# Causal attention of a mixture-of-experts layer rewritten: projections between the steps, ones beside the values, trimmed diagonals

**Profiler page.** One profiled execution on the slowest core, in us unless ns is written; L12 is line 12 of the kernel. 1 busy time (PEld: TensorE's weight loads), 2 busy tenths in 40 slices (PEclk: granted clock), 3 DMA queues, 4 the chain that ended last, 5 costly groups with the idle time before them and its releaser, 6 DMA issues. The chain is left out here.

```text
span 3539.0 us, 39369 instructions; the slowest of 8 cores (3505.0 to 3539.0 us)
## 1 busy us (share of the span) xinstructions
PE 2632.5 (74%) x14934; PEld 1371.2 (39%) x14934; DVE 648.6 (18%) x751; ACT 885.0 (25%) x1280; POOL 743.9 (21%) x717
## 2 busy tenths in 40 slices
PE   3876777677676016841849989999999999999970
PEld 2311221221121002310314456767666666666640
DVE  0334333333332016100000000000000000000017
ACT  1042344335333002300202211313132222222222
POOL 1212202220120016003000013333323333333312
PEclk9977877877787558975979999999999999999985
DMA  8699999999997984897981359214449126711128
GB/s 190 169 109 118 109 109 109 109 110 109 109 109 99 162 150 165 156 131 180 120 123 39 123 187 337 88 35 122 150 126 319 38 64 199 238 31 43 31 88 311
DMA packets 141428, 470.25 MB, mean 133 GB/s; under 512 B 46478, under 2 KB 47295, under 8 KB 104128
## 3 DMA queue, kind: packets, MB, share of 16 engines
q0 software_dynamic: 88400, 331.89, 54.5%
q1 hardware_dynamic: 52848, 135.85, 12.2%
HBM read 805.20 MB, written 224.92 MB: 291 GB/s over the span
## 5 line engine op out<-in xcount | busy, mean ns | idle before, releaser
L857 PE MATMUL p<-xT,ringA 128*128 128x256 bf16 x5888 | 651.9, 273 | 36.0 <-ACT h L907 24.9
L877 PE MATMUL p<-ringB,h 128*128 128x512 bf16 x2944 | 646.3, 379 | 0.0
L857 PEld LDWEIGHTS p<-xT,ringA 128*128 128x128 bf16 x5888 | 575.3, 98 | 113.8 <-issue 41.8
L907 ACT ACTIVATE h<-p,b1g 128x256 bf16<-128x256 f32 x736 | 344.4, 474 | 1023.1 <-PE p L857 1001.9
L395 ACT ACTIVATE et<-pS,cst 128x1024 bf16<-128x1024 f32 x320 | 373.9, 1204 | 538.1 <-PE pS L375 394.5
L877 PEld LDWEIGHTS p<-ringB,h 128*128 128x128 bf16 x2944 | 286.3, 98 | 332.0
L842 PE MATMUL p<-ringB,h 128*128 128x512 bf16 x1024 | 237.1, 395 | 193.3 <-DVE misc L1042 168.4
L789 POOL DMA_INDIRECT ringA<-wex,widx x184 | 183.7, 999 | 518.7 <-PE p L857 406.4
L789 POOL DMA_INDIRECT ringB<-wex,widx x184 | 183.3, 996 | 508.9 <-PE p L877 440.4
L842 PEld LDWEIGHTS p<-ringB,h 128*128 128x128 bf16 x1024 | 102.8, 101 | 325.8 <-issue 215.6
L819 PE MATMUL p<-xT,ringA 128*128 128x512 bf16 x1024 | 224.3, 382 | 5.9 <-ACT h L896 5.0
(11 more groups left out here) (151 smaller groups left out, 1854.6 us busy)
## 6 DMA issues: line engine op xcount, KB each, us to landing
wex<-wr POOLq DMA_DIRECT2D x32, 4096.0 KB, 322.0
hs<-misc SPq DMA_DIRECT2D x92, 256.0 KB
wsh<-wr POOLq DMA_DIRECT2D x4, 4096.0 KB, 95.1
xs<-zeros SPq DMA_DIRECT2D x23, 512.0 KB, 8.9
xT<-xs SPq DMA_DIRECT2D x23, 512.0 KB
xstage<-x SPq DMA_DIRECT2D x16, 512.0 KB, 3.5
xres<-x SPq DMA_DIRECT2D x16, 512.0 KB, 3.7
ringA<-wsh SPq DMA_DIRECT2D x8, 1024.0 KB, 88.0
```

The source lines that it names most:

```text
L857: mm = pe.matmul(p1[i % 3][:, 0:BT], wslot(c)[:, (oc % 4) * 1024 + k * 128:(oc % 4) * 1024 + k * 128 + 128], xbT[b % 2][:, k * BT:(k + 1) ...
L877: mm = pe.matmul(p2[v % 4][:, :], h[:, kc * BT + t * 128: kc * BT + t * 128 + 128], wslot(c)[:, k8 * 512:(k8 + 1) * 512], start=(kc == 0), ...
L907: act.activation(out=h[:, oc * BT:(oc + 1) * BT], in_=p1[i % 3][:, 0:BT], func=AF.Silu, bias=b1g[b % 2][:, oc:oc + 1]).then_inc(h_rdy, 1)
```

**Old kernel.**

- time, median of 3 runs: 3561.77 us (3558.22 to 3564.05)
- the profiled execution: 3540.53 us, span 3539.0 us (slowest core)
- TensorE matmul busy: 2632.5 us (74% of the span)
- VectorE, ScalarE, GpSimd busy: 648.6, 885.0, 743.9 us
- DMA: 470.25 MB, mean 133 GB/s
- GpSimd's DMA queue (casts, gathers): 331.89 MB, 54.5% of the 16 engines' span

**Task.**

```python
q, k, v = x @ Wq + bq, x @ Wk + bk, x @ Wv + bv      # 16 heads of 64
q, k = rope(q), rope(k)
scores = q @ k.T / sqrt(64) + where(causal, 0, -10000)
x = layernorm(x + softmax(scores) @ v @ Wo + bo)
gates = softmax(relu(x @ Wr1 + br1) @ Wr2 + br2)     # 8 experts
tg, ti = top_k(gates, 2); tg = softmax(tg / 2)
out = silu(x @ Ws1 + bs1) @ Ws2 + bs2                # shared expert, 1024 -> 4096 -> 1024
for e in range(8):                                   # routed experts, same sizes
    out += sum(tg * (ti == e)) * (silu(x @ We1[e] + be1[e]) @ We2[e] + be2[e])
x = layernorm(x + out)
```

**Patch.**

- Projection of pair j+1 is spread over the 40 steps of pair j (`fill`); pair 0 is projected in block A. Weights for q and k lie in the space of `ctx`.
- Each value tile holds, for a pair, 64 columns of head A, 64 ones, 64 of head B. One matmul a head with 128 of these columns gives values and sums, in place of one with 64 and one with a single column, which ran for the two heads on halves of the array. The norm matmuls and the 1-partition reciprocals are gone: VectorE copies values and sums out of PSUM and takes one reciprocal of 128 partitions.
- On diagonal tiles scores, exp and values leave out the columns that lie wholly ahead of the keys, and the mask matmul has 128 columns.
- Rotated keys of the two heads lie in separate tiles; scores still contract over 64 rows a head.
- x is loaded and cast to bf16 by four DMAs and transposed in bf16; the zeroing of `xs` and the load of the value bias stand behind the constants in SyncE's queue.
- The casts move: expert 0 from block A, 1 to 4 at the pairs 1, 3, 5 and 7, 5 in block C, 6, 7 and 8 in the block of the shared expert (7 and 8 behind the scatters). Three blocks no longer drain GpSimd at their end.

```diff
+    def proj_pe(pe, j, m):
+        i, k = m // 9, m % 9
+        if i < 8 and k < 8:
+            n = 8 * j + i
+            if k == 0:
+                if i == 0:
+                    pe.wait_ge(wqk_ld[j], 32)
+                if n >= 2:
+                    pe.wait_ge(t1_rdy, n - 1)
+            w = wqk[:, (2 * j + i % 2) * 1024 + k * 128:(2 * j + i % 2) * 1024 + (k + 1) * 128]
+            mm = pe.matmul(pP[n % 2][:, :], w, xbf[:, k * S + (i // 2) * 512: k * S + (i // 2) * 512 + 512],
+                           start=(k == 0), stop=(k == NCH - 1))
+            if k == NCH - 1:
+                mm.then_inc(pj_mm, 1)
+        elif k == 8 and (i > 0 or j >= 2):
+            swap_pe(pe, 8 * j + i - 1)
+    def swap_pe(pe, n):
+        pe.wait_ge(pj_ev, n + 1)
+        pe.matmul(pP[n % 2][:, :], prm[:, :], qk_sb[n % 4][:, :], start=True, stop=True).then_inc(rot_mm, 1)
+    def proj_dve(dve, j, m):
+        i, k = m // 9, m % 9
+        if i < 8 and k == 7:
+            n = 8 * j + i
+            if n >= 4:
+                dve.wait_ge(rope_c, n - 3)
+            dve.wait_ge(pj_mm, n + 1)
+            bias = (bq_sb, bk_sb)[i % 2]
+            dve.tensor_scalar_add(qk_sb[n % 4][:, :], pP[n % 2][:, :], bias[:, j:j + 1]).then_inc(pj_ev, 1)
+        elif k == 8 and (i > 0 or j >= 2):
+            swap_dve(dve, 8 * j + i - 1)
+    def swap_dve(dve, n):
+        g = (n % 8) // 2
+        if n >= 2:
+            dve.wait_ge(rope_rdy, n - 1)
+        dve.wait_ge(rot_mm, n + 1)
+        dve.tensor_tensor(t1f[n % 2][:, :], pP[n % 2][:, :], ropes[:, g * 512:(g + 1) * 512],
+                          ALU.mult).then_inc(t1_rdy, 1)
+    def rope_pool(pool, n):
+        j, i = n // 8, n % 8
+        g = i // 2
+        sl = slice(g * 512, (g + 1) * 512)
+        pool.wait_ge(pj_ev, n + 1)
+        if n >= 1:
+            pool.wait_ge(rope_rdy, n)
+        pool.tensor_tensor(tc[n % 2][:, :], qk_sb[n % 4][:, :], ropec[:, sl], ALU.mult).then_inc(rope_c, 1)
+        pool.wait_ge(t1_rdy, n + 1)
+        pool.wait_ge(rope_c, n + 1)
+        if i == 0 and j >= 2:
+            pool.wait_ge(sc_mm, STEPS * (j - 1))
+        if i % 2 == 0:
+            pool.tensor_tensor(qr[j % 2][:, sl], tc[n % 2][:, :], t1f[n % 2][:, :], ALU.add).then_inc(rope_rdy, 1)
+        else:
+            pool.tensor_tensor(kr[j % 2][0][0:64, sl], tc[n % 2][0:64, :], t1f[n % 2][0:64, :],
+                               ALU.add).then_inc(kr_half, 1)
+            pool.wait_ge(kr_half, 4 * j + i // 2 + 1)
+            pool.tensor_tensor(kr[j % 2][1][64:128, sl], tc[n % 2][64:128, :], t1f[n % 2][64:128, :],
+                               ALU.add).then_inc(rope_rdy, 1)
...
+                for g in range(4):
+                    pool.dma_start(out=xst[:, g * 4096:(g + 1) * 4096].rearrange("p (t d) -> p t d", t=4),
+                                   in_=d["x"][g * 512:(g + 1) * 512, :].rearrange("(t p) d -> p t d", p=128)
+                                   ).then_inc(x_ld[g], 16)
+                def wqk_load(j):
+                    for n, nm in enumerate(("wqr", "wkr")):
+                        pool.dma_start(out=wqk[:, (2 * j + n) * 1024:(2 * j + n + 1) * 1024],
+                                       in_=d[nm][j].rearrange("p k c -> p (k c)")).then_inc(wqk_ld[j], 16)
+                wqk_load(0)
                 for k in range(NCH):
                     pool.dma_start(out=wv_sb[:, k * D:(k + 1) * D],
                                    in_=d["wv"][k * 128:(k + 1) * 128, :]).then_inc(wv_ld, 16)
+                pool.memset(zeros[:, :], 0.0).then_inc(zero_rdy, 1)
+                pool.memset(ones_bb[:, :], 1.0)
+                for j in range(1, NCH):
+                    wqk_load(j)
+                cast_expert(pool, 0)
+                pool.wait_ge(xT_mm, NT)
+                pool.memset(vbuf.rearrange("p (n c) -> p n c", c=192)[:, :, 64:128], 1.0)
+                pool.wait_ge(const_ld, CONST_ALL)
+                for n in range(8):
+                    rope_pool(pool, n)
...
+                pe.wait_ge(xbf_rdy, NT)
+                for m in range(72):
+                    proj_pe(pe, 0, m)
...
+                    dve.tensor_tensor(
+                        bass.AP(vbuf, tt * VT + ng * 768, [[VW, 128], [192, 4], [128, 2], [1, 64]]),
+                        pV[gi % 3].rearrange("p (j h c) -> p j h c", j=4, h=2),
+                        bvb[:, ng * 512:(ng + 1) * 512].rearrange("p (j h c) -> p j h c", j=4, h=2),
+                        ALU.add).then_inc(v_rdy, 1)
...
+        def fill(a):
+            l = a % STEPS
+            return l + 8 * (1 + (l >= 4) + (l >= 12) + (l >= 24)) + 1
...
+                for j in range(1, NCH):
+                    if j % 2 == 1:
+                        cast_expert(pool, (j + 1) // 2)
+                    if j == 3:
...
+                def scores(s):
+                    j, w, kt = where(s)
+                    if kt == 0:
+                        pe.wait_ge(rope_rdy, 8 * j + 2 * (w + 1))
+                    if s >= 2:
+                        pe.wait_ge(exp_rdy, s - 1)
+                    c0 = max(0, kt * 128 - 512 * w)
+                    diag = kt >= 4 * w
+                    for h in range(2):
+                        mm = pe.matmul(pS[s % 2][:, 512 * h + c0:512 * h + 512],
+                                       kr[j % 2][h][64 * h:64 * h + 64, kt * 128:(kt + 1) * 128],
+                                       qr[j % 2][64 * h:64 * h + 64, 512 * w + c0:512 * w + 512],
+                                       start=True, stop=not diag)
+                    if diag:
+                        for h in range(2):
+                            mm = pe.matmul(pS[s % 2][:, 512 * h + c0:512 * h + c0 + 128], identb[:, :],
+                                           trit[:, :], start=False, stop=True)
+                    mm.then_inc(sc_mm, 1)
+                def av(s):
+                    j, w, kt = where(s)
                     W = 4 * j + w
                     first, last = kt == 0, kt == NKT[w] - 1
+                    c0 = max(0, kt * 128 - 512 * w)
                     pe.wait_ge(exp_rdy, s + 1)
+                    for h in range(2):
+                        if first and W > 0:
+                            pe.wait_ge(pc_free, 4 * (W - 1) + 2 * (h + 1))
+                        v0 = kt * VT + j * 192 + h * 64
+                        va = vbuf[:, v0:v0 + 128]
+                        mm = pe.matmul(pC[h][:, c0:512], va, et_sb[s % 4][:, 512 * h + c0:512 * h + 512],
+                                       start=first, stop=last)
+                    mm.then_inc(av_mm, 1)
+                for t in range(ALL + 2):
+                    if t < ALL:
+                        scores(t)
+                    a = t - 2
+                    if a >= 0:
+                        j = a // STEPS
+                        if j + 1 < NCH:
+                            for m in range(fill(a - 1) if a % STEPS else 0, fill(a)):
+                                proj_pe(pe, j + 1, m)
+                        av(a)
+                        if a == STEPS * (NCH - 1):
+                            swap_pe(pe, 8 * NCH - 1)
...
-                    pe.matmul(pCt[W % 2][0:64, :], vbuf[:, kt * D + hA * 64: kt * D + hA * 64 + 64],
-                              et[:, 0:512], start=first, stop=False, tile_position=(0, 0),
-                              skip_group_check=True)
-                    pe.matmul(pCt[W % 2][64:128, :], vbuf[:, kt * D + hB * 64: kt * D + hB * 64 + 64],
-                              et[:, 512:1024], start=first, stop=last, tile_position=(0, 64),
-                              skip_group_check=True)
-                    pe.matmul(pSm[W % 2][0:1, :], ones_b[:, :], et[:, 0:512], start=first, stop=False,
-                              skip_group_check=True)
-                    pe.matmul(pSm[W % 2][64:65, :], ones_b[:, :], et[:, 512:1024], start=first, stop=last,
-                              tile_position=(0, 64), skip_group_check=True).then_inc(av_mm, 1)
...
+                    act.activation(out=et_sb[s % 4].rearrange("p (h q) -> p h q", h=2)[:, :, c0:512],
+                                   in_=pS[s % 2].rearrange("p (h q) -> p h q", h=2)[:, :, c0:512],
+                                   func=AF.Exp, bias=cst[:, 0:1], scale=cst[:, 1:2]).then_inc(exp_rdy, 1)
...
+                def take(W):
+                    j, w = W // 4, W % 4
+                    dve.wait_ge(av_mm, STEPS * j + STEP0[w] + NKT[w])
+                    if W >= 2:
+                        dve.wait_ge(ctx_rdy, W - 1)
+                    dve.tensor_copy(nu[W % 2][0:64, :], pC[0][0:64, :]).then_inc(pc_free, 1)
+                    dve.tensor_copy(sm[W % 2][0:64, :], pC[0][64:128, :]).then_inc(pc_free, 1)
+                    dve.tensor_copy(nu[W % 2][64:128, :], pC[1][64:128, :]).then_inc(pc_free, 1)
+                    dve.tensor_copy(sm[W % 2][64:128, :], pC[1][0:64, :]).then_inc(pc_free, 1)
 
                 def finish(W):
                     j, w = W // 4, W % 4
```

(155 more changed lines are left out.)

158 lines of the change are left out of this document (18 added, 140 removed).

**Effect.** Run time went down by 3.0%.

The change made the kernel faster: the ratio to the kernel before is 0.9702 (95% interval 0.9669 to 0.9734), about 106 us of 3563. In two of the first four runs of the changed kernel (3450.72 to 3707.15 us) the cores of one die ran at a lower granted clock, so their plain median, 3561.4 us, says nothing of the change, and every ratio here leaves such runs out. The profiled execution has a span of 3449.1 us.

A forecast was written before the change was run, and what follows sets the result against it. TensorE and ScalarE paced attention, with DMA weight casts as second bound holding back most of its gain. 300 us gained at the output projection less 110 in the shared expert's block gave 190: 3562 to 3372 us, range 3250 to 3465.

The forecast's parts named there:

- attention would end about 450 us earlier: Attention: less TensorE work, 50 to 60 us a pair, done at 600 to 700 us, some 450 us earlier.
- a forecast of 318: Exp in attention: 320 at 1.204 us, with 16 of 40 steps trimmed to 5/8, would be 318 us.
- most of this would not reach the end: After attention: nine casts still need 1440 us of DMA; a backlog of about 400 us meets the output projection.
- the wait of the routed experts for all nine: Routed experts: they wait for all nine casts, 9 x 160 = 1440 us of DMA.
- the block of the output projection would end between 1060 and 1190 us: Output projection's block: loads crawl behind casts; it ends at 1060 to 1190 us instead of 1427, 300 us earlier.
- casts 0 to 4 were to be through by 900 us: DMA queue: casts 0 to 4 run from about 100 to 900 us, cast 5 to 1060.
- The forecast gave each cast 160 us: DMA engines: six casts between 158 and 1121 us, so an expert costs at most 160 us.
- the third cast in the shared expert's block would cost about 110 us: Shared expert's block: three casts instead of two, 160 us more DMA, of which 110 us is charged.
- The first term: Output projection's block: 300 us gained by ending earlier.
- the second: Shared expert's block: 110 us lost to its third cast.
- The strongest way to the other side: Blocks A, C and shared expert: loads and stores stand behind every cast, gain eaten, about 3590 us; slower given 0.03.

**Why the prediction was right on the way, and too high on the gain.**

The forecast was 3372 us, a gain of 190; the measured gain is 106 us (ratio 0.9702, which puts the kernel at about 3456 us against 3562). That lies within the stated range of 3250 to 3465 us, but 9 us from its end.

**Main cause.** Nine casts of expert weights from f32 to bf16 keep the DMA engines full for most of the first 1830 us in both kernels (between 1160 and 1251 us, with no cast under way after the change, their share is 0.41). The two blocks between attention and the routed experts need loads, and these crawl beside the casts; attention runs beside them unhurt. With the casts of the eight routed experts left out of both kernels, the routed experts began 416 us earlier with the change (at 1352 and not at 1768 us). The times were 2799.7 and 3248.9 us, 449 apart, of which some 33 came in the routed experts, where the slower run had a granted clock of 0.91 and the other 0.96. With the casts in, the routed experts began 88 us earlier (1998 and not 2086), and the gain was 106. In attention the DMA share is 1.00 in both kernels; attention ends at 680 us and not at 1107. Waits for loads issued by SyncE last 30 us and more while GpSimd's casts run. The Trainium skill, "DMA: Bandwidth & Descriptors", section "SWDGE vs HWDGE vs iDMA", says that DMAs of all issuing engines run on the same 16 DMA engines and interleave; the trace agrees, with a DMA share of 1.00 and those waits.

**That attention would end about 450 us earlier, at 600 to 700 us: right.** The scores ran from 175 to 680 us, 63 us a pair against 50 to 60 forecast. Exp took 327.3 us against a forecast of 318 (which scales the busy total before, 373.9 us; from 320 times 1.204 us, as the forecast words it, 327 would come out). The granted clock rose from 0.79 to 0.92.

**That most of this would not reach the end, because of the casts: right. That the wait of the routed experts for all nine is what holds them: not so.** With every score matmul done five times attention ended 176 us later and the kernel took only about 26 us more; done twice, 46 us later, the ratio stayed at 0.97. But the last cast was through at about 1830 us, 168 us before the routed experts began. TensorE was full for those 168 us with the shared expert. The casts act through the loads of the blocks ahead.

**That the block of the output projection would end between 1060 and 1190 us, 300 us earlier than before: wrong, and this is the step that failed.** It ended at 1251 us, 176 us earlier. Two sizes in it were off. First, casts 0 to 4 were to be through by 900 us and cast 5 by 1060; they landed at 985 and 1158. The forecast gave each cast 160 us. Cast 0 was issued at 19 us beside the loads of x and the weights and landed at 284. The next two took 166 us each, and casts 3 and 4, in part beside SyncE's first loads for the output projection's block, 185 each. Cast 5 took 173. Second, the block is not done when the casts are: eleven of the 16 tiles (5 to 13 us each) and the block's end were left when the tiles began to come quickly, and the block ended 93 us after cast 5 landed. The block is also not a slow start that later work makes good: with casts running it finishes one tile in 32 to 37 us, where without casts all 16 tiles take 161 us.

**What I had not seen: a stand of 305 us for two loads of 2 KB.** The router's second weight was issued behind the casts of experts 3 and 4 in the same queue, and TensorE waited for it ahead of its first matmul of the output projection. It looks like the culprit and is not. With these loads issued early the output projection began at 697 and not at 987 us, the residual loads' wait grew from 199.7 to 426.9 us, and the routed experts began at the same 1998 us (ratio 0.9661, interval 0.961 to 0.9712, against 0.9669 to 0.9734). The loads took 345 us from issue to landing for 2 KB. The Trainium skill, "DMA: Bandwidth & Descriptors", section "SWDGE vs HWDGE vs iDMA", says that within one queue of a DMA engine descriptors start in order; that measurement agrees.

**That the third cast in the shared expert's block would cost about 110 us: near in size, but only one side of the move.** The block grew from 659 to 747 us, by 88. The forecast named the move of that cast as a loss. Its other side, one cast fewer ahead of the output projection, is hidden in the 300 us of the step before, and it is the larger. With the casts in their old blocks (and the router's loads early) the shared expert's block fell from 771 to 672 us, the output projection's ended at 1390 and not at 1227 us, and the kernel's ratio went from 0.966 to 0.988. So the move gains some 78 us, and the rest of the change with the router's loads early some 43. In the kernel before, a cast beside the output projection cost 148 us (306 with one cast, 158 without) and one beside the shared expert 84 (659 with two, 492 without). A part of the loss in the shared expert's block stood in no term: SyncE waited 161.3 us for scatters that stand behind a cast in GpSimd's queue, against 50.4 us without casts, and issued most base rows only after that.

**The sum.** Forecast: 300 gained at the output projection's block, 110 lost in the shared expert's. Measured: 176 and 88, so 88 at the start of the routed experts, and 90 in the span (3539.0 to 3449.1). The first term was 124 us too high and the second 22 too high; the second miss hid a little of the first. The strongest way to the other side, casts holding up every load and store so that all is eaten (3590 us), came half true: the output projection did stand until 987 us, yet for the router's two loads in the casts' own queue; the residual loads come one in 32 to 37 us and do not wait for the last cast.

**What to carry to other kernels.**

When a background stream keeps the DMA engines full, a faster stage ahead of the wait for it only moves the wait; add up the stream's bytes over its rate first, and then the work that is still to do behind it. Then ask where each piece of the stream costs least: here beside the shared expert (84 to 99 us a cast) and not beside the output projection (148 to 163 us). That the second loads and stores more for each microsecond of matmuls is the likely reason, and was not tried by itself. A long wait for a tiny load is worth removing only once a run without it shows that the next wait is not the same resource.

**What the runs showed of the hardware that was not expected.**

- Attention did not feel the casts at all: 505 us from first to last score with the DMA share at 1.00 (175 to 680), and 505 us (183 to 688) at 0.21 without the casts.
- Loads beside casts are slow, and slower behind loads of their own queue. In the crawl, with the router's loads early, a residual load of 512 KB took 65.8 us (median) from issue to landing with two in flight, so one came in about 33 us; without casts beside them, late in the changed kernel's block, such loads took 4.1 us. Two residual loads took 133 to 134 us, and both were issued just behind SyncE's eight loads of 1024 KB, which took 69 to 144 us themselves.
- A long wait for a load need not be a slow load. A base row of the shared expert's block was waited for 122.8 us (117.3 before the change), but SyncE issued it only at 1493.8 us, behind its wait for the scatters, and it had landed by 1498.
- In attention extra score matmuls were cheap: 640 more added 46 us (726 against 680), with the busy time of the score matmuls up from 121.0 to 184.6 us. The granted clock in attention was 0.92 with TensorE 81% busy, and 0.98 at 93% with five times the scores.
